# A sequence recommender's output product spread over the bodies by a table, its last block in two halves

### What does this kernel compute?

```python
mask = (input_ids != NUM_ITEMS).astype(jnp.float32)[..., None]
seq = item_emb[input_ids] + pos_emb[None]
seq = seq * mask
for i in range(NBLOCKS):                      # 2
    x = _layernorm(seq, ln1_g[i], ln1_b[i])
    q = x
    x = _mha(q, seq, Wq[i], bq[i], Wk[i], bk[i], Wv[i], bv[i])   # 1 head, causal, key mask
    x = x + q
    x = _layernorm(x, ln2_g[i], ln2_b[i])
    res = x
    x = jax.nn.relu(x @ W1[i] + b1[i]) @ W2[i] + b2[i]
    x = x + res
    seq = x * mask
seq_emb = _layernorm(seq, lnf_g, lnf_b)[:, -1, :]
return seq_emb @ out_item_emb.T               # (512, 25000)
```

### What was edited?

A table LOTS gives the number of pieces for each body: 3, 3, 13, 24, 24, 21 and 13 in bodies 5 to 11; body 12 has none. Where a body has more than 13, a second piece ("M") runs right behind the first ("L") at some places, in the next double bank. The last output block of 128 rows becomes two blocks of 64 rows: steps 6 and 7 have a final round each, of half the width (w = 32 columns where FC = 64), in bodies 9 and 10. Round 3 (step 6) feeds thirteen pieces and round 4 (step 7) the last thirteen. A piece of such a half block is 64 rows by 2000 items (the last of each half 64 by 1000): four matmuls on quarters of the array, one copy, two stores of 250 KB.

```diff
+        ROUNDS = {1: 0, 3: 1, 5: 2, 6: 3, 7: 4}
+        LOTS = {1: 3, 2: 3, 3: 13, 4: 24, 5: 24, 6: 21, 7: 13}
+        SLOTS = CH // 2 + 1
...
+        def width(i):
+
+            return FC if i < STEPS - 2 else LC
...
         def runs(stage, p, i):
 
-            if stage == "L":
-                return 1 <= i <= STEPS and (p < CH // 2 or i % 2 == 1)
-            return 0 <= i < STEPS and (stage not in FINAL or i % 2 == 1)
+            if stage in "LM":
+                many = min(max(LOTS.get(i, 0) - (SLOTS) * (stage == "M"), 0), SLOTS)
+                return (p + 1) * many // (SLOTS) > p * many // (SLOTS)
+            return 0 <= i < STEPS and (stage not in FINAL or i in ROUNDS)
...
-        def place(i, j):
-
-            return (i - 1) // 2, (j if i % 2 else (CH + 1) // 2 + j)
+        def place(q):
+
+            whole = (NT - 1) * CH
+            if q < whole:
+                return q // CH, q % CH, False
+            return STEPS - 2 + (q - whole) // SLOTS, (q - whole) % SLOTS, True
...
+                if not half:
+                    sp.dma_start(out[P * b:P * b + P, c * NC:c * NC + NC], slot).then_inc(l_st[q % OUTS], 16)
+                else:
+                    m = NC if c < CH // 2 else NB
+                    for e in range(2):
+                        sp.dma_start(out[D * b:D * b + D, 2 * NC * c + m * e:2 * NC * c + m * e + m],
+                                     slot[D * e:D * e + D, 0:m]).then_inc(l_st[q % OUTS], 16)
...
-            def product(i, j):
-
-                q = unit[i, j]
-                b, c = by_unit[q]
-                pe.wait_ge(f_act, b * NF_ACT + F_FEAT)
-                pe.wait_ge(l_load[c // GROUPS[0]], GROUPS[c // GROUPS[0]] * 16)
-                free(pe, "L", i, j)
-                for h in range(2):
-                    mm(home["L", j][:, W * h:W * h + NB], FT[D * h:D * h + D, b, :],
-                       items[D * h:D * h + D, c, :]).then_inc(l_mm, 1)
+            def product(i, j, stage="L"):
+
+                if not runs(stage, j, i):
+                    return
+                q = unit[stage, i, j]
+                b, c, half = by_unit[q]
+                of = features(b if half else 2 * b + 1)
+                pe.wait_ge(f_act, (ROUNDS[b if half else 2 * b + 1] + 1) * NF_ACT)
+                for k in range(len(GROUPS)):
+                    pe.wait_ge(l_load[k], GROUPS[k] * 16)
+                free(pe, stage, i, j)
+                to = home[stage, j]
+                if not half:
+                    for h in range(2):
+                        mm(to[:, W * h:W * h + NB], of[D * h:D * h + D, :], items[D * h:D * h + D, c, :]).then_inc(l_mm, 1)
+                    return
+                if c == CH // 2:
...
+                for e in range(2):
+                    for h in range(2):
+                        o = h ^ e
+                        last = mm(to[D * o:D * o + D, W * h:W * h + NB], of[D * h:D * h + D, :],
+                                  items[D * h:D * h + D, 2 * c + o, :])
+                        if e == 1:
+                            last.then_inc(l_mm, 1)
...
-                if 1 <= n - 4 <= STEPS:
+                if 0 < n - 4 < STEPS:
                     product(n - 4, 0)
+                    product(n - 4, 0, "M")
```

More of the change, by code:

```diff
@@ L308, in build, with stored @@
                     holder[d] = stage, p, n - k
-                    if stage == "L":
-                        unit[n - k, p] = len(unit)
-        assert len(unit) == NT * CH
-        def place(i, j):
-            return (i - 1) // 2, (j if i % 2 else (CH + 1) // 2 + j)
-        by_unit = {q: place(i, j) for (i, j), q in unit.items()}
+                    if stage in "LM":
+                        unit[stage, n - k, p] = len(unit)
+        def place(q):
[3 more added lines that the diff above has]
+            return STEPS - 2 + (q - whole) // SLOTS, (q - whole) % SLOTS, True
+        by_unit = {q: place(q) for q in unit.values()}
+        UNITS = len(unit)
+        assert UNITS == (NT - 1) * CH + 2 * SLOTS
+        def stored(q):
+            return sum(32 if by_unit[r][2] else 16 for r in range(q % OUTS, q + 1, OUTS))
         def free(eng, stage, i, p):
@@ L330, in free, with features @@
                         eng.wait_ge(done[q], j + 1)
+        def features(i):
+            if i < STEPS - 2:
+                return FT[:, ROUNDS[i], :]
+            return FT[:, NT - 1, D * (i % 2):D * (i % 2) + D]
         n_const = [0]
@@ L743, in final_root @@
                     settled()
             def final_norm(i):
-                b = i // 2
-                final_root()
+                if i not in ROUNDS:
+                    return
+                b, w = ROUNDS[i], width(i)
+                final_root(w)
                 dve.wait_ge(f_act, b * NF_ACT + F_C)
-                final(dve.tensor_tensor(fzn, fzc, fy, ALU.mult))
+                final(dve.tensor_tensor(fzn[:, 0:w], fzc[:, 0:w], fy[:, 0:w], ALU.mult))
             def final_norm2(i):
-                b = i // 2
@@ L759, in final_out @@
+                b, w = ROUNDS[i], width(i)
                 dve.wait_ge(f_pe, b * NF_PE + F_P6)
-                final(dve.scalar_tensor_tensor(out=fzy, in0=side[:, P:P + FC], scalar=v1(B21), in1=fzx,
+                final(dve.scalar_tensor_tensor(out=fzy[:, 0:w], in0=side[:, P:P + w], scalar=v1(B21), in1=fzx[:, 0:w],
                                                op0=ALU.add, op1=ALU.add))
                 settled()
-                final(dve.tensor_tensor(fzy, fzy, mlast[:, b * FC:b * FC + FC], ALU.mult))
+                final(dve.tensor_tensor(fzy[:, 0:w], fzy[:, 0:w], mlast[:, columns(i)], ALU.mult))
@@ L786, in body @@
                     front_norm(n - 1, 0)
-                if 0 < n - 4 < STEPS and (n - 4) % 2:
+                if 0 < n - 4 < STEPS:
                     final_norm2(n - 4)
@@ L832, in body @@
                     pre_norm(n, 0)
-                if 0 < n - 3 < STEPS and (n - 3) % 2:
+                if 0 < n - 3 < STEPS:
                     final_sums(n - 3)
@@ L968, in final_centre @@
             def final_centre(i):
-                b = i // 2
+                if i not in ROUNDS:
+                    return
+                b, w = ROUNDS[i], width(i)
                 act.wait_ge(f_pe, b * NF_PE + F_P2)
-                act.activation(fzc, side[:, P:P + FC], ACT.Copy).then_inc(f_act, 1)
-                act.activation(fzs, side[:, P:P + FC], ACT.Square).then_inc(f_act, 1)
+                act.activation(fzc[:, 0:w], side[:, P:P + w], ACT.Copy).then_inc(f_act, 1)
+                act.activation(fzs[:, 0:w], side[:, P:P + w], ACT.Square).then_inc(f_act, 1)
@@ L974, in final_affine @@
             def final_affine(i):
-                act.wait_ge(f_dve, i // 2 * NF_DVE + F_ZN)
-                act.activation(fzx, fzn, ACT.Identity, bias=v1(LN2B1), scale=v1(LN2G1)).then_inc(f_act, 1)
-            def final_hidden(i):
-                act.wait_ge(f_pe, i // 2 * NF_PE + F_P5)
-                act.activation(fzh, side[:, P:P + FC], ACT.Relu, bias=v1(B11)).then_inc(f_act, 1)
+                if i not in ROUNDS:
+                    return
+                w = width(i)
+                act.wait_ge(f_dve, ROUNDS[i] * NF_DVE + F_ZN)
@@ L982, in final_centre2 @@
+                act.activation(fzx[:, 0:w], fzn[:, 0:w], ACT.Identity, bias=v1(LN2B1), scale=v1(LN2G1)).then_inc(f_act, 1)
+            def final_hidden(i):
+                if i not in ROUNDS:
+                    return
+                w = width(i)
+                act.wait_ge(f_pe, ROUNDS[i] * NF_PE + F_P5)
+                act.activation(fzh[:, 0:w], side[:, P:P + w], ACT.Relu, bias=v1(B11)).then_inc(f_act, 1)
             def final_centre2(i):
-                b = i // 2
+                if i not in ROUNDS:
+                    return
+                b, w = ROUNDS[i], width(i)
@@ L991, in final_features @@
+                b, w = ROUNDS[i], width(i)
                 act.wait_ge(f_dve, b * NF_DVE + F_ZN2)
-                to = FT[:, b, :].rearrange("p (g h s) -> p g h s", h=2, s=2)
-                of = fzn.rearrange("p (g s) -> p g s", s=2)
+                to = features(i).rearrange("p (g h s) -> p g h s", h=2, s=2)
+                of = fzn[:, 0:w].rearrange("p (g s) -> p g s", s=2)
                 for dup in range(2):
@@ L1066, in body @@
                     last_keys(n - 2)
-                if 1 <= n - 4 <= STEPS:
+                if 0 < n - 4 < STEPS:
                     drain(n - 4, 8)
-                if 0 < n - 3 < STEPS and (n - 3) % 2:
+                    drain(n - 4, 8, "M")
+                if 0 < n - 3 < STEPS:
                     final_centre2(n - 3)
-                if 1 <= n - 4 <= STEPS:
+                if 0 < n - 4 < STEPS:
                     drain(n - 4, 9)
+                    drain(n - 4, 9, "M")
                     drain(n - 4, 10)
+                    drain(n - 4, 10, "M")
                 if 0 <= n < STEPS:
@@ L1087, in body @@
                     front_turned(n, 0)
```

(97 more changed lines are left out.)

111 lines of the change are left out of this document (66 added, 45 removed), and 20 rows, old and new, of the table TURNS.

### What did one profiled run look like?

The page is one execution under the profiler, slowest core; times in us unless marked ns, Lnnn a source line. Parts: engine busy times, 40 slices in busy tenths (PEclk is TensorE's granted clock), DMA queues, the critical chain, the costliest instruction groups (busy, mean ns, idle before and its releaser), DMA issues.

```text
span 568.1 us, 16062 instructions
## 1 busy us (share of the span) xinstructions
PE 443.9 (78%) x6680; PEld 274.2 (48%) x6696; DVE 379.3 (67%) x987; ACT 323.0 (57%) x405; POOL 276.4 (49%) x262
## 2 busy tenths in 40 slices
PE   0013857798889879688989998949999999998773
PEld 0012447557456746656654565526654665443331
DVE  2735375999986898999997588846994766613000
ACT  0000512655652765565677666926786578787674
POOL 5777777777757787777778467700000000000000
PEclk9999965999895989999998999989999999999797
DMA  5536887865865767653278868972134246488698
GB/s 108 26 27 94 28 78 28 80 79 41 63 74 27 81 26 79 27 27 25 26 165 107 165 116 103 124 159 97 51 148 182 86 165 261 182 339 336 255 407 324
DMA packets 29111, 68.37 MB, mean 120 GB/s; under 512 B 8016, under 2 KB 12016, under 8 KB 29040
## 3 DMA queue, kind: packets, MB, share of 16 engines
q0 software_dynamic: 8192, 8.40, 35.8%
q1 hardware_dynamic: 20848, 58.95, 27.1%
HBM read 16.13 MB, written 51.20 MB: 119 GB/s over the span
## 4 chain that ended last, share of the span: by engine, by line
PE 36%; DVE 7%; ACT 5%; issue 5%; DMA 5%; ACTq 0%; DVEq 0%
PE dbl L1105 31%; PE dbl L1110 5%; DMA scores_out<-ost 5%; ACT ost L1007 2%; ACT FT L996 1%; ACT zq L862 1%; DVE fin L740 1%; DVE fin L742 0%; DVE fin L738 0%; DVE seq2T L607 0%; DVE seq L539 0%; DVE zq L598 0%; DVE seq L536 0%; DVE offs L547 0%; DVE st L613 0%
## 5 line engine op out<-in xcount | busy, mean ns | idle before, releaser
L384 POOL DMA_INDIRECT emb<-item_emb,idx x256 | 274.9, 1074 | 93.9 <-issue 90.8
L1007 ACT ACTIVATE ost<-dbl 128x1000 f32<-128x1000 f32 x100 | 99.2, 1003 | 34.2 <-PE dbl L1105 27.2
L1105 PE MATMUL dbl<-items,FT 64*128 64x500 f32 x400 | 108.3, 639 | 12.2 <-ACT ost L1007 5.1
L1110 PE MATMUL dbl<-ident,seq 128*128 128x128 f32 x256 | 38.7, 300 | 49.3 <-DVE seq L473 48.4
L1110 PEld LDWEIGHTS dbl<-ident,seq 128*128 128x128 f32 x256 | 31.4, 154 | 60.9 <-issue 36.9
L1105 PEld LDWEIGHTS dbl<-items,FT 64*128 64x128 f32 x400 | 34.5, 192 | 49.7 <-issue 41.5
L862 ACT ACTIVATE seqT<-dbl 128x1024 f32<-128x1024 f32 x16 | 16.4, 1024 | 52.7 <-PE dbl L1110 52.5
L862 ACT ACTIVATE KT<-dbl,vec 128x1024 f32<-128x1024 f32 x32 | 35.5, 1109 | 13.4 <-PE dbl L1105 13.4
L1105 PEld LDWEIGHTS dbl<-halves,xT 128*128 128x128 f32 x256 | 35.2, 220 | 15.1 <-issue 15.0
L467 DVE TENSOR_TENSOR seq<-emb,pos 128x1024 f32<-128x1024 f32 x16 | 19.6, 1226 | 31.5 <-DMA emb<-item_emb,idx 31.1
L1105 PE MATMUL dbl<-halves,xT 128*128 128x2 f32 x256 | 36.5, 273 | 2.7 <-DVE st L553 2.0
(11 more groups left out here) (169 smaller groups left out, 837.6 us busy)
## 6 DMA issues: line engine op xcount, KB each, us to landing
scores_out<-ost SPq DMA_DIRECT2D x100, 500.0 KB, 3.5
items<-items_t SPq DMA_DIRECT2D x25, 250.0 KB
emb<-item_emb,idx POOLq DMA_INDIRECT x256
zq<-tri_c SPq DMA_DIRECT2D x1, 384.0 KB, 3.0
wbd<-weights SPq DMA_DIRECT2D x2, 160.0 KB, 3.8
KT<-ids_tok SPq DMA_DIRECT2D x1, 128.0 KB, 2.0
KT<-ids_last SPq DMA_DIRECT2D x2, 64.0 KB, 2.5
ident<-ident_c SPq DMA_DIRECT2D x1, 64.0 KB, 2.2
```

The source lines that it names most:

```text
L384: pool.indirect_dma_start(out=emb[:, u, D * t:D * t + D], out_offset=None, in_=item_emb, in_offset=bass.IndirectOffsetOnAxis(ap=idx[:, col ...
L1007: act.activation(ost[:, q % OUTS, :, :], home["L", j][:, :].rearrange("p (h n) -> p h n", h=2)[:, :, 0:NB], ACT.Copy).then_inc(l_out, 1)
L1105: return pe.matmul(o, l, r, start=start, stop=True, skip_group_check=True)
L1110: last = pe.transpose(bank[:, P * j:P * j + P], src[:, P * j:P * j + P], ident[:, :])
```

### How fast was the old version?

| what | value |
|---|---|
| time, median of 3 runs | 570.11 us (564.2 to 575.41) |
| the profiled execution | 569.87 us, span 568.1 us |
| granted TensorE clock, mean of the span | 0.941 |
| TensorE matmul busy | 443.9 us (78%) |
| VectorE busy | 379.3 us (67%) |
| ScalarE busy | 323.0 us (57%) |
| GpSimd busy | 276.4 us (49%) |
| written to HBM | 51.20 MB |

### Faster or slower?

Run time went up by 6.5%.

| what | before | after |
|---|---|---|
| time, median of 4 runs each | 571.43 us (564.2 to 575.41) | 604.07 us (603.0 to 605.15) |
| ratio | | 1.065 (1.055 to 1.075) |
| span of the profiled execution | 568.1 us | 601.0 us |
| TensorE, VectorE, ScalarE busy | 443.9, 379.3, 323.0 us | 448.7, 383.3, 323.9 us |
| granted TensorE clock, mean | 0.941 | 0.931 |

What follows compares the result with a forecast made beforehand. TensorE was taken to bound the fronts and the work behind them, VectorE the stretch ahead, stores the end. 570 - 22 + 29 - 18 = 559, less 2 for stores: 557 us, between 543 and 572.

Steps and rivals of the forecast that it cites:

- Bodies 5 and 6, with three pieces each, fall back to VectorE's pace and give back 22 us: Bodies 5 and 6 last 57.6 and 65.5 us with TensorE as chain; at VectorE's pace, estimated 50 and 51 us.
- the 2 us for stores that no longer compete with the gathers: Last term of the sum: 2 us more off 559 us, for stores no longer competing with the gathers.
- The rival that saw these bodies held by the gathers: Bodies 5 and 6 give back only 8 us; part of the 580 us case; slower by over 2% had 0.09.
- 69 pieces in bodies 8 to 10 where 37 stood cost 32 times 1.1 us of TensorE: Bodies 8 to 10: 32 more pieces are 35 us; idle TensorE time and better overlap take back about 6: plus 29.
- The prediction's strongest way to the other side: Gathers hold bodies 5 and 6, stores pace bodies 8 to 10, VectorE's extra-round chain open: 580 us; over 2% slower, 0.09.
- The extra final round is hidden under pieces: The final round added by the half blocks was to add no time, being hidden under pieces.
- 13 half pieces behind the last features, at 1.3 us, save 18 us: At the end, bytes of about 12.5 whole pieces instead of 25: 12 times 1.3 us, less slow start, minus 18.

Runs made afterwards that it cites:

- the run without both costs: The kernel after, with six second pieces' banks changed and each half piece stored by one store of 128 rows, at wrong output places: 577.05 us, ratio 1.014.

### Why was the prediction wrong?

It forecast 557 us (543 to 572), faster; measured were 604 us, 1.065 (1.055 to 1.075) of before. **The loss has two main causes. In the doubled bodies 8 and 9 most second pieces stand in the bank of the first piece right behind them, so TensorE waits until ScalarE has emptied it (19.8 us of such waits, where bodies 8 to 10 had 0.6 us before), and its clock falls as well: changing only the banks of six second pieces brought 604.1 to 588.2 us, 1.065 of before to 1.041. And a half piece leaves by two stores of 64 rows, which move 277 GB/s where stores of 128 rows move 392: with one store of 128 rows for each half piece as well (which puts half pieces at wrong places of the output), the kernel took 577.1 us, 1.014 (0.993 to 1.036) of before.**

- *Bodies 5 and 6, with three pieces each, fall back to VectorE's pace and give back 22 us: right.* They gave 24.5 us (44.3 and 54.3 us, where 50 and 51 were estimated), and VectorE was busy 89.0 of their 98.6 us. Body 7 kept its 51 to 52 us; the 2 us for stores that no longer compete with the gathers cannot be told apart. The rival that saw these bodies held by the gathers (8 us back) is wrong.
- *69 pieces in bodies 8 to 10 where 37 stood cost 32 times 1.1 us of TensorE, less 6 us for idle time and better overlap, 29 us in all: this is the step that failed.* They cost 66.8 us, 37.8 more. It priced a piece by TensorE's matmul time alone, put the wait for a free bank at nothing and took it for granted that a second piece fills idle time. Before, neighbouring pieces had different banks even where nothing ran between them; seven of the eleven second pieces of a body of 24 went into the bank of the next first piece. The table TURNS was not followed for bodies in which the other stages have ended. In the profiled executions bodies 8 to 10 took 136.8 us, 118.9 with six banks changed, and 114.9 with stores of 128 rows as well. So of the 37.8 us about 18 are the banks, about 4 the stores, and 16 stay with both taken away.
- *The clock fell behind the waits.* In body 8, after waits of 2.69, 2.46 and 2.22 us, the pairs took 3.70 us instead of 1.95; between 465 and 480 us the granted clock was 0.59, a mix of 1.2 and 2.4 GHz. In body 9, behind waits of 2.69, 2.43 and 2.22 us, it fell less: two pairs took 1.95 and 2.56 us, and the clock between 515 and 530 us was 0.89. With other banks and the same instructions it was 1.00 over both bodies. The Trainium skill, "TensorE: Matmul & The Clock Gate", section "A second HAM failure mode: psum-queue depth-cycling", tells of a bf16 kernel whose turning through PSUM banks left TensorE idle so often that its clock went up and down; the trace agrees, with these 0.59 and 1.00.
- *The stores were not what slowed bodies 8 and 9.* With half of each store's bytes left out (half of the output unwritten) they took 103.0 us together instead of 104.5. The prediction's strongest way to the other side had bodies 8 to 10 at the stores' pace; for 8 and 9 that is not what happened. Body 10, with its thirteen half pieces, does feel them: 32.0 us with the six banks changed, 27.4 with stores of 128 rows as well.
- *The extra final round is hidden under pieces: not contradicted.* With at most one piece at a place, and the added round, bodies 8 to 10 took 72.8 us for 39 pieces, where 37 took 70.0 before.
- *13 half pieces behind the last features, at 1.3 us, save 18 us: mis-sized.* They saved 10.6 us. 1.3 us was the pace of stores of 128 rows. With the half blocks alone, and the pieces spread as before, 26 half pieces stood behind the last features: they took 1.69 us each with two stores of 64 rows (1.83 in a steady stretch) and 1.32 with one of 128 rows (1.26). In the run without both costs 22.6 us followed the last features instead of 39.3, a saving of 16.7. Issuing the two stores of a half piece on two queues instead of one left the time as it was (589 us beside 587). The Trainium skill, "DMA: Bandwidth & Descriptors", section "Rules for kernel authors", advises one transfer of 128 partitions over two of disjoint halves, since the halves share the same engines; the runs agree, with 1.69 us for two and 1.32 for one.
- *Even without both costs the spread gains nothing that can be measured.* In the profiled execution of that run bodies 8 to 10 took 114.9 us where 70.0 stood: 45 us for 32 more pieces, 1.4 us each, against 24.5 us given back by bodies 5 and 6 in the kernel after and 16.7 at the end. The estimate of 0.9 us for a piece (29 us for 32) was too low by a third even there. TensorE still waited 15.5 us for evictions in that run: two of the seven shared banks were left, and a piece can still wait for the one two pieces ahead. The stores ran at 370 GB/s in its body 10, close to the 392 to 404 GB/s that long rows of pieces reach.

Three things are open. Why transfers of 64 rows are slower is not shown: a row has the same number of bytes, and neither the matmuls nor the queue explain it. The run with two stores of 64 rows has 26 stores more than the one with a store of 128, and 416 more packets of under 512 bytes (8448 against 8032): 16 for each store, so the 64-row stores carry twice as many of these for the same bytes. Whether they are the cost was not tested. Of the 17.6 us that the changed banks took from bodies 8 and 9, 11.5 are waits; how much of the rest is the lowered clock is not separated. And the half blocks by themselves, with stores of 128 rows, still took 1.018 (1.004 to 1.031) of before: the last features stood 5.5 us later, for a cause that no run settles.

### What carries over to other kernels?

When work is moved to a place where its neighbours have ended, follow each buffer's users in the new order: a rotation that was safe with other stages in between can put two neighbours into one bank. Price a moved piece by what it costs where such pieces already stand close together (here 1.3 to 1.4 us), not by the busy time of one engine (1.1 us). Cutting a block in half to shorten the end is worth its saving only if the smaller stores keep their rate; here only stores over all 128 partitions did.

### What did the runs show of the hardware?

- Stores from SBUF to HBM ran at 404 GB/s before (540 to 562 us, DMA share 1.02) with 128 rows of 4,000 bytes, and at 277 GB/s (DMA share 0.84) with two stores of 64 rows of 4,000 bytes for the same slot.
- While a DMA engine worked on the packets of stores it moved 20.8 GB/s with 64 rows and 25.0 with 128 rows, and 26 stores more for the same bytes came with 416 more packets of under 512 bytes, 16 for each store.
- The issue of a store by SyncE took 332 ns with 128 rows and 467 ns with 64 rows; with two stores of 64 rows one behind the other, 829 ns each (medians).
- Waits of 2.2 to 2.7 us between pairs of matmuls were followed by the lower clock in body 8 (0.59 over 15 us, a pair in 3.70 us instead of 1.95) and less so in body 9 (0.89 over 15 us, pairs in 1.95 and 2.56 us).
